# Three attention layers of a graph network: other chunk widths, and a share of the exponent's limit on VectorE

## The diff under test

The chunks become 3, 6, 6, 6 and 4 tiles. In the last chunk of a layer the limit at zero for every odd source tile is taken from ScalarE and done by VectorE, as a second instruction behind the raw exponent: it adds the source term and takes the minimum with zero, in place. ScalarE then does one Exp for such a step, with no sign turned. A new semaphore orders VectorE's two instructions, and the next layer's preparation waits for the last Exp where it waited for the last limit.

```diff
-GCHUNK = [3, 4, 6, 6, 6]
+GCHUNK = [3, 6, 6, 6, 4]
...
+    def bounded_by_dve(c, k):
+        return c == GC - 1 and k % 2 == 1
...
                 if layer > 0:
-                    dve.wait_ge(s["exponent_bounded"], layer * STEPS)
+                    dve.wait_ge(s["exp_ready"], layer * STEPS)
...
-                v.scalar_tensor_tensor(by_tile(ring[:, n % RING, 0:width(c)]), by_tile(rrow[:, 0:width(c)]), k_s[:, k:k + 1],
-                                       in_psum(ROW1, c), ALU.add, ALU.max).then_inc(s["exponent_ready"], 1)
+                slot = ring[:, n % RING, 0:width(c)]
+                op = v.scalar_tensor_tensor(by_tile(slot), by_tile(rrow[:, 0:width(c)]), k_s[:, k:k + 1],
+                                            in_psum(ROW1, c), ALU.add, ALU.max)
+                if bounded_by_dve(c, k):
+                    op.then_inc(s["exponent_raw"], 1)
+                    dve.wait_ge(s["exponent_raw"], g // GC * (NT // 2) + k // 2 + 1)
+                    op = v.tensor_scalar(slot, slot, asd[:, g // GC % 2, 0, k:k + 1], 0.0, ALU.add, ALU.min)
+                op.then_inc(s["exponent_ready"], 1)
...
+            bounded = 0
...
                         act.wait_ge(s["exponent_ready"], n + 1)
-                        act.activation(slot, slot, ACT.Relu, scale=-1.0, bias=neg_a_s[:, k:k + 1]).then_inc(s["exponent_bounded"], 1)
-                        act.wait_ge(s["exponent_bounded"], n + 1)
-                        act.activation(slot, slot, ACT.Exp, scale=-1.0).then_inc(s["exp_ready"], 1)
+                        if bounded_by_dve(c, k):
+                            act.activation(slot, slot, ACT.Exp).then_inc(s["exp_ready"], 1)
+                        else:
+                            bounded += 1
+                            act.activation(slot, slot, ACT.Relu, scale=-1.0, bias=neg_a_s[:, k:k + 1])\
+                               .then_inc(s["exponent_bounded"], 1)
+                            act.wait_ge(s["exponent_bounded"], bounded)
+                            act.activation(slot, slot, ACT.Exp, scale=-1.0).then_inc(s["exp_ready"], 1)
```

More of the change, by code:

```diff
@@ L1255, in attention @@
              "first_read", "shift_chain", "extremes", "extremes_all", "max_step", "max_transposed", "node_rows", "row1_in_psum",
-             "row2_in_psum", "row2_copied", "exponent_ready", "exponent_bounded", "exp_ready", "weight_ready", "product_done",
+             "row2_in_psum", "row2_copied", "exponent_raw", "exponent_ready", "exponent_bounded", "exp_ready", "weight_ready", "product_done",
              "sums_copied", "projected", "absorbed", "ones16", "degrees_summed", "degrees_read", "degrees_final", "x_last", "x_done")
```

## The program it belongs to

```python
def _gat_conv(x, src, dst, W, a_src, a_dst, b, n_nodes):
    h = x @ W
    alpha_s = h @ a_src
    alpha_d = h @ a_dst
    e = alpha_s[src] + alpha_d[dst]
    e = jnp.where(e > 0, e, 0.2 * e)
    m = jax.ops.segment_max(e, dst, num_segments=n_nodes)
    m = jnp.where(jnp.isfinite(m), m, 0.0)
    ex = jnp.exp(e - m[dst])
    s = jax.ops.segment_sum(ex, dst, num_segments=n_nodes)
    alpha = ex / (s[dst] + 1e-16)
    out = jax.ops.segment_sum(alpha[:, None] * h[src], dst, num_segments=n_nodes)
    return out + b
...
h = _gat_conv(x, src, dst, W1, a1s, a1d, b1, n)      # self loops were added to src and dst
h = jax.nn.relu(h)
h = _gat_conv(h, src, dst, W2, a2s, a2d, b2, n)
h = jax.nn.relu(h)
return _gat_conv(h, src, dst, W3, a3s, a3d, b3, n)
```

## Baseline

| what | value |
|---|---|
| median of 3 runs | 2339.74 us (2337.18 to 2343.3) |
| the profiled execution, its span | 2340.22 us, 2338.4 us |
| attention layers, first to last product of the features | 1477.1 to 2183.5 us |
| second layer, GpSimd's first step to the end of its last | 1720.61 to 1936.95 us |
| its chunks of 3, 4, 6, 6, 6 tiles | 37.0, 41.9, 48, 47, 42.4 us |

### Its profile

How to read it: one execution, slowest core, us unless ns; L and a number is a source line. 1 busy time by engine, 2 the same in 40 slices (tenths; PEclk the granted TensorE clock), 3 DMA queues, 4 the chain that set the end, 5 groups by cost and what they waited for, 6 DMA issues and landing times. The chain is left out here.

```text
span 2338.4 us, 34869 instructions
## 1 busy us (share of the span) xinstructions
PE 1768.6 (76%) x8596; PEld 852.4 (36%) x8597; DVE 1648.2 (70%) x4217; ACT 1248.4 (53%) x2397; POOL 1107.6 (47%) x1007
## 2 busy tenths in 40 slices
PE   2777776846788878888878886678967886788676
PEld 0222223522344444443433445233332433233344
DVE  7999995353566655665655655999599977997554
ACT  6777774122333333333333341689848994799411
POOL 0000000026666666665666652478836883688500
PEclk9999998977989998998999895899979997999877
DMA  5000001011111111111111113000000000000000
GB/s 162 0 0 0 0 0 68 1 52 27 36 29 29 29 33 29 29 31 31 30 28 29 32 34 90 1 1 1 0 1 1 1 0 1 1 1 0 14 1 14
DMA packets 29627, 50.61 MB, mean 22 GB/s; under 512 B 12820, under 2 KB 13826, under 8 KB 29054
## 3 DMA queue, kind: packets, MB, share of 16 engines
q0 software_dynamic: 17664, 18.12, 4.8%
q1 hardware_dynamic: 11890, 31.59, 4.3%
HBM read 36.58 MB, written 7.39 MB: 19 GB/s over the span
## 5 line engine op out<-in xcount | busy, mean ns | idle before, releaser
L800 POOL DMA_INDIRECT adj<-h_table,l_idx x544 | 556.7, 1023 | 320.2 <-issue 148.4
L990 DVE TENSOR_SCALAR adj<-adj,node_key 125x1024 f16<-125x1024 f16 x825 | 372.4, 494 | 358.6 <-remote 170.3
L1556 POOL TENSOR_TENSOR gat_ring<-gat_ring,adj 125x750 f32<-125x750 f32 (+2 forms) x375 | 502.9, 1341 | 214.4 <-ACT gat_ring L1615 210.6
L935 PE MATMUL psum<-adj,x_sb 125*128 125x512 f16 x1650 | 436.2, 405 | 158.2 <-DVE adj L990 150.6
L1449 DVE SCALAR_TENSOR_TENSOR gat_ring<-x_sb,gat_node,psum 125x750 f32<-125x750 f32 (+2 forms) x375 | 320.9, 864 | 51.9 <-PE psum L1691 41.7
L863 ACT ACTIVATE l_z<-psum 128x320 f32<-128x320 f32 x204 | 89.1, 437 | 471.7 <-remote 229.9
L1613 ACT ACTIVATE gat_ring<-gat_ring,gat_node 125x750 f32<-125x750 f32 (+2 forms) x375 | 304.2, 811 | 62.9 <-DVE gat_ring L1449 59.3
L1688 PE MATMUL psum<-gat_ring,gat_hx 125*65 125x500 f32 (+1 forms) x500 | 253.6, 599 | 71.1 <-POOL gat_ring L1556 70.3
L935 PEld LDWEIGHTS psum<-adj,x_sb 125*128 125x128 f16 x1650 | 160.5, 102 | 367.0 <-DVE adj L990 193.9
L378 PE MATMUL psum<-col_hot,src_hot 128*128 128x500 bf16 x808 | 205.3, 375 | 110.4 <-DVE src_hot L307 90.4
L1615 ACT ACTIVATE gat_ring<-gat_ring 125x750 f32<-125x750 f32 (+2 forms) x375 | 271.8, 725 | 11.9
(11 more groups left out here) (245 smaller groups left out, 2011.0 us busy)
## 6 DMA issues: line engine op xcount, KB each, us to landing
adj<-h_table,l_idx POOLq DMA_INDIRECT x544
adj<-key_table SPq DMA_DIRECT2D x33, 250.0 KB
adj<-adj SPq DMA_DIRECT2D x3, 1662.5 KB
adj_saved<-adj SPq DMA_DIRECT2D x1, 3840.3 KB
adj<-adj_saved SPq DMA_DIRECT2D x5, 688.2 KB
x_sb<-in_x SPq DMA_DIRECT2D x1, 781.2 KB
x_saved<-x_sb SPq DMA_DIRECT2D x1, 781.2 KB
out<-x_sb SPq DMA_DIRECT2D x5, 156.2 KB
```

Source lines behind the costliest of these rows:

```text
L800: pool.indirect_dma_start(out=to[:, t, :], out_offset=None, in_=table[:, :], in_offset=bass.IndirectOffsetOnAxis(ap=index[:, t:t + 1], axi ...
L935: last = pe.matmul(psum[:, PAIR[half] + t, :], h_parts[:, k, :], select[0:P, k % SELECTS, t * GE:(t + 1) * GE], start=(k == 0), stop=(k == ...
L990: v.tensor_scalar(select[0:P, k % SELECTS, :], keys, node_key[:, k:k + 1], None, ALU.is_equal).then_inc(s_sel, 1)
L1556: pool.tensor_tensor(slot, slot, adj[:, k, cols(c)], ALU.mult).then_inc(s["weight_ready"], 1)
```

## Timing with the edit

Run time stayed within half a per cent, down by 0.48%.

The changed kernel took 2326.94 us in the median of 12 runs (2322.15 to 2334.06), against 2338.46 us for the kernel before in the same comparison: a ratio of 0.9952, with a 95% interval of 0.9942 to 0.9961, or some 11 us less. That lies inside the forecast range, but it is half of the 22 us that were forecast.

What follows compares the result with a forecast made beforehand. VectorE was taken to bound the first four chunks and GpSimd the changed last one. Terms summed to -6.4 us a layer, up to -8 with hiding; -7.2 taken, times three -22 us, giving 2318 us, range 2306 to 2331.

Steps and rivals of the forecast that it cites:

- 0.8 us that they were to hide: First two chunks: they might hide a little of their growth, moving a layer's sum from -6.4 us to -7.2 us.
- VectorE bounds the front chunks: First four chunks: VectorE is slowest; wider maxima add 5.8 us to the first chunk, wider exponents 6.5 us to the second.
- The third chunk's -2.1 us: Third chunk of each layer: 8 maxima for the last chunk shrink, saving 2.1 us.
- The fourth chunk's -2.5 us: Fourth chunk: 17 maxima shrink by 4.5 us, but ScalarE and GpSimd need about 1.7 us a step, so -2.5 us.
- The last chunk: Each layer's last chunk: GpSimd becomes slowest at 27.9 us, against 41 us before, saving 13.3 us.
- a limit on VectorE for 0.4 to 0.7 us: Last chunk: 12 limits at 0.4 to 0.7 us each, estimated, put VectorE at 23 to 27 us.
- the way to a slower kernel: Last chunk: limits hold back GpSimd's products, alternating steps wait, 1.5 us a step; about 2349 us (chance of slower 0.06).
- The end of a layer, -0.8 us: Layer's end: reading, projecting and dividing four tiles instead of six saves 0.8 us.

## Looking back

### Why the prediction was right in direction and range, and twice too large in the gain

The kernel became faster by 0.48% (0.39 to 0.58), some 11 us, where 22 us (0.93%) had been forecast. The main cause of what was measured is a trade inside each layer: the last chunk, of four tiles instead of six, became 13.2 us shorter on average, while the first two chunks, which take the two tiles over, became 13.2 us longer. What is left is the third and fourth chunk, -3.9 us a layer, and the three layers took 697.7 us instead of 709.4, 11.8 us less. A net of 4 us between terms of 13 us was forecast as 7.2 us, so errors near 1 us in single terms took half of it: 0.9 us more paid in the first two chunks, 0.8 us that they were to hide and did not, 1.3 us missing in the third chunk and 0.8 us at the layer's end, against 0.6 us more than forecast in the fourth.

- **VectorE bounds the front chunks: right, and more strictly than the sum used it.** The forecast charged the first two chunks 12.3 us for wider maxima and exponents, and then let them hide 0.8 us, for which it had no row. They hid nothing and paid 13.2 us. VectorE was busy for 36.31 of 36.70 us of a first chunk before and 42.54 of 43.60 us after. The 22 wider maxima made 5.7 us of its growth there; the larger reduction of the chunk's maxima (0.94 instead of 0.68 us) added 0.26, and in the first two layers a 0.7 us wait for TensorE's rows of the wider second chunk came on top, which nothing had been set aside for. That wait goes with TensorE's clock: in the second layer the first twelve of the small matmuls that make those rows took 2.61 us at a granted clock of 0.56, mostly the lower of its levels (1.2 GHz); in the third layer they took 1.57 us at 1.00 (2.4 GHz), and VectorE did not wait at all. In the four traces with these widths it waited 0.7 us in the eight layers where part of these matmuls ran below 1.00, and not in the four where all of them ran at it; no run set the clock by itself. Another 0.7 us of the first chunk's +7.0 is no work: GpSimd's first product of the wider second chunk comes 2.89 us behind VectorE's first exponent instead of 2.20, and the second chunk counts that much less. With the widths changed and no limit moved, the front four chunks took the same 182.9 us a layer as with the whole change, so this price is the widths' alone.
- **The third chunk's -2.1 us: the mechanism right, the size off.** Its maxima did shrink, by 1.9 us in all, but the chunk gained 0.8 us. From VectorE's first exponent to its first of the next chunk it became 1.2 us shorter; the other 0.45 us passed to the fourth chunk, whose first product comes 3.33 us behind its exponent instead of 2.88. Within the 1.2 us a small step of VectorE, adding to and scaling 125 x 6 values, took 0.86 us where it had taken 0.24, the one after next took 0.31 instead of 0.50, and dividing by the weights' sums now serves six tiles and not four (0.57 instead of 0.42 us). The trace puts the long steps down to GpSimd: of the 70 such small steps in the changed kernel's layers, the 18 that began while a product of GpSimd ran took 0.31 to 1.44 us and ended 0.02 us behind that product, and the other 52 took 0.16 to 0.25 us. No run tested it by itself. With the widths alone the third chunk was the same 47.4 us, so the moved limits have no part in it.
- **The fourth chunk's -2.5 us: right, near enough** (-3.1 us, of which 0.45 us is the shift just named), with ScalarE taking over as its limit: 42.5 us busy of 43.9, where VectorE has 38.0 and GpSimd 39.4.
- **The last chunk: right at -13.3 us (measured -13.2), with two errors that cancelled by luck.** GpSimd did become its slowest engine, 27.9 of 29.2 us busy. But the forecast took a limit on VectorE for 0.4 to 0.7 us, and it took 0.99 us on average, 0.48 to 1.39: where it met a running product of GpSimd, the limit ended 0.28 us behind it (31 of 36 limits), and the next product was often longer too (1.24 instead of 1.07 us). With the limit written so that one of its inputs lies in PSUM it took 0.735 us every time, the chunk took 27.6 us instead of 29.4, and the layers gained 16.9 us instead of 11.8. So this collision cost about 5 us of the layers. In the forecast it stood as the way to a slower kernel, at some 9 us a layer; it is real, at 1.9. It did not show as a miss because the sum put the chunk at 41 us before and 27.9 us after, where it took 42.7 and 29.4 us: both 1.5 to 1.7 us too low. The Trainium skill's page "SBUF — State Buffer" (section "Who interferes with whom") states that a VectorE instruction in a two-port mode and a GpSimd instruction shut each other out for their whole length, and that one with at most one SBUF input, outside those modes, does not contend; the trace names no mode, but its times agree, with 0.48 to 1.39 us for the form on SBUF alone and 0.734 to 0.739 us for the one with an input in PSUM.
- **The end of a layer, -0.8 us: wrong, 0.0 in the first two layers.** The forecast had no row for this term. Reading, projecting and dividing four tiles did bring VectorE sooner to the maximum over the sources, 4.45 us behind GpSimd's last product instead of 5.67 us. But GpSimd then reduces that maximum over the partitions, and in both kernels the trace has records of a switch (MODIFY_POOL_CONFIG) between its last product and that reduction. The reduction began 5.6 to 5.9 us behind them at all four layer ends, which after the change is 1.62 us behind VectorE's maximum (second layer), where it had been 0.20 us. With a small product in place of the reduction the stretch from one layer's last product to the next one's first exponent fell from 26.7 and 26.9 us to 25.2 us. The Trainium skill's page "GPSIMD Engine Reference" (section "2.1 Instruction dispatch") names a load of code of approximately 6 us at the first call of a newly loaded function; the trace agrees in size, with 5.84 us from the switch to the reduction at the second layer's end. At the last layer's end, where no reduction follows, the gain did come: VectorE's last sum ended 5.54 us behind GpSimd's last product instead of 6.54.
- **Both parts of the change are needed.** By one trace each, the widths without the moved limits gave 5.7 us in the layers (ScalarE then holds the last chunk at 31.6 us), the moved limits with the old widths 1.7 us (GpSimd holds it at 42.0 us), both together 11.8 us.

What stays open: why the first layer's last chunk was 0.7 to 0.8 us longer than the others' before and after the change (all of it stands at one step, the thirteenth of 25), and what the third chunk would gain if its small steps met no product.

### What to carry to other kernels

When a change moves work from one stage to another, price it at each stage by the engine that bounds that stage, and look at how full that engine is: an engine with 0.4 us of slack in 37 us hid nothing here, and a small net of large terms needs a range as wide as the errors of the terms. Before VectorE takes work over beside a busy GpSimd, look at where the operands lie: the limit that reads one operand from PSUM is longer when alone (0.735 against 0.48 us) and shorter in company (0.735 against 0.99 us). And when a stage becomes shorter, ask what fixed delay ran hidden beside it; here nearly 6 us in which GpSimd got ready for its reduction had just been covered.

### What the hardware showed that was not expected

- The limit on SBUF data alone took 0.48 us for 125 x 500 values at best and 1.39 us at worst in the same chunk, by where GpSimd stood; with six tiles it averaged 1.48 us, and GpSimd's products rose from 1.58 to 1.70 us beside it.
- At both layer ends where a reduction over the partitions follows GpSimd's products, it began 5.6 to 5.9 us behind the records of the switch, before the change and after it; after it, the trace puts the wait down to "issue".
- TensorE's granted clock averaged 0.81 over the second layer's first chunk before and 0.67 after, a mix of its two levels of 1.2 and 2.4 GHz; the engine was busy for 25.3 of 36.7 and 30.5 of 43.6 us there. In the last chunk it stayed at 2.4 GHz (1.00). Twelve small matmuls of rows took 2.61 us at the end of that first chunk after the change (granted clock 0.56), and twelve more 1.52 us a moment later (0.97).
